# Finer tile orders in the last expert group, attention output transposed four tiles at a time, and routing work moved between steps

**Profiler page.** One profiled execution on the slowest core, in us unless ns is written; L12 is line 12 of the kernel. 1 busy time (PEld: TensorE's weight loads), 2 busy tenths in 40 slices (PEclk: granted clock), 3 DMA queues, 4 the chain that ended last, 5 costly groups with the idle time before them and its releaser, 6 DMA issues.

```text
span 930.8 us, 16602 instructions
## 1 busy us (share of the span) xinstructions
PE 802.5 (86%) x5463; PEld 425.5 (46%) x5463; DVE 465.2 (50%) x1776; ACT 752.4 (81%) x1028; POOL 334.9 (36%) x403
## 2 busy tenths in 40 slices
PE   4398999987688989898889898999889879999992
PEld 3287888766411222222222222322112268888881
DVE  7857322566566475324545545434443457422463
ACT  3347888754499989999899999999999947888881
POOL 2777777445401210010210002100570424776552
PEclk9999999999899999999999999999999979999996
DMA  8523422311101000000000000005111012432424
GB/s 243 139 81 87 138 86 83 100 43 56 49 1 46 1 1 2 1 1 2 1 1 2 1 1 1 2 5 178 38 55 25 30 41 58 127 97 78 150 81 135
DMA packets 65098, 52.78 MB, mean 57 GB/s; under 512 B 7846, under 2 KB 58839, under 8 KB 65008
## 3 DMA queue, kind: packets, MB, share of 16 engines
q1 hardware_dynamic: 55920, 34.73, 13.7%
q0 software_dynamic: 9088, 16.94, 5.6%
HBM read 29.56 MB, written 23.90 MB: 57 GB/s over the span
## 4 chain that ended last, share of the span: by engine, by line
PE 49%; ACT 22%; DVE 15%; issue 11%; POOL 1%; DMA 1%; ACTq 0%; DVEq 0%; POOLq 0%; SPq 0%
ACT arena L1391 22%; PE psum L1472 13%; PE psum L1485 12%; PE psum L1577 9%; PE psum L1563 3%; PE psum L1504 3%; PE psum L1451 2%; PE psum L1539 2%; PE psum L1460 2%; PE psum L1515 1%; DVE oT L1070 1%; DVE X L1023 1%; POOL chosen_y L798 1%; PE psum L1510 1%; PE psum L1534 1%
## 5 line engine op out<-in xcount | busy, mean ns | idle before, releaser
L1391 ACT ACTIVATE arena<-psum 128x1024 f32<-128x1024 f32 x512 | 474.5, 1130 | 27.0 <-PE psum L1563 26.7
L1577 PE MATMUL psum<-arena,V 128*16 128x512 f32 x2048 | 271.8, 603 | 14.3 <-DVE oT L1070 13.8
L790 POOL DMA_INDIRECT sorted_x<-XN,dest x128 | 124.5, 972 | 143.6 <-DVE dest L951 106.1
L1364 ACT ACTIVATE arena<-psum,arena 128x256 f32<-128x256 f32 x312 | 138.1, 473 | 39.1 <-PE psum L1472 38.5
L1472 PE MATMUL psum<-arena 128*128 128x256 f32 x624 | 150.6, 385 | 0.6 <-DVE arena L1040 0.6
L1485 PE MATMUL psum<-arena 128*128 128x256 f32 x624 | 149.4, 383 | 0.0
L1563 PE MATMUL psum<-weights 32*128 32x512 f16 x1024 | 101.9, 388 | 44.0 <-ACT arena L1391 38.8
L798 POOL DMA_INDIRECT chosen_y<-own,y_at x108 | 105.6, 978 | 82.0 <-DVE own L1047 56.5
L1472 PEld LDWEIGHTS psum<-arena 128*128 128x128 f32 x624 | 114.1, 193 | 14.4 <-DVE arena L1040 1.0
L1485 PEld LDWEIGHTS psum<-arena 128*128 128x128 f32 x624 | 114.1, 192 | 13.5
L1563 PEld LDWEIGHTS psum<-weights 32*128 32x128 f16 x1024 | 26.0, 91 | 161.6 <-ACT arena L1391 129.0
(11 more groups left out here) (178 smaller groups left out, 781.1 us busy)
## 6 DMA issues: line engine op xcount, KB each, us to landing
xs<-sorted_x SPq DMA_DIRECT2D x78, 130.0 KB, 2.2
weights<-chosen_y SPq DMA_DIRECT2D x5, 1024.0 KB, 5.3
weights<-in_L_ffn_W_dram SPq DMA_DIRECT2D x2, 2048.0 KB, 8.9
weights<-in_L_ffn_W_dram SPq DMA_DIRECT2D x16, 256.0 KB, 6.5
sorted_x<-zeros SPq DMA_DIRECT2D x23, 130.0 KB, 6.0
X<-in_L_attn_x_dram SPq DMA_DIRECT2D x8, 256.0 KB, 4.5
sorted_x<-XN,dest POOLq DMA_INDIRECT x128, 2.4
weights<-chosen_y SPq DMA_DIRECT2D x1, 2048.0 KB, 8.3
```

The lines of the kernel that those rows point to most:

```text
L790: pool.indirect_dma_start(xs_dram, bass.IndirectOffsetOnAxis(ap=dest[:, k, i:i + 1], axis=0), XN[:, i, :], None).then_inc(scattered[G.g], 16)
L1364: act.activation(hid[:, N % 2, c, :], bank[c][:, 0:ST], ACT.Relu, bias=wbuf[:, N % 2, B1_AT + c:B1_AT + c + 1]).then_inc(relu_done, 1)
L1391: act.activation(probs[:, u % PSLOTS, :], psum[:, at:at + 2, :].rearrange("p b n -> p (b n)"), ACT.Exp, scale=UNSCALE).then_inc(exp_done, 1)
L1577: mm = pe.matmul(bank[6][32 * j:32 * j + VW, :], V[:, b % 2, c, 4 * g + j, :], probs[:, u % PSLOTS, j % 2 * 512:(j % 2 + 1) * 512], start= ...
```

**Starting point.**

| | us |
|---|---|
| median of 3 runs | 934.98 (930.02 to 937.72) |
| the profiled execution | 932.62, span 930.8 |
| PE busy | 802.5 (86%) |
| ACT busy | 752.4 (81%) |
| DVE busy | 465.2 (50%) |
| POOL busy | 334.9 (36%) |

**Task.**

```python
def ffn(x):                       # 8 experts, 2 chosen for each token
    scores = einsum('bsd,de->bse', x, Wr) + br
    topk_idx = top_k(scores, 2)
    weights = softmax(scores on the two chosen experts)
    for i in range(8):
        h = relu(xi @ W1[i] + b1[i])            # 128 -> 512
        out += (h @ W2[i] + b2[i]) * weights[..., i]
def attn(x):
    q, k = rms_norm(proj(Wq)), rms_norm(proj(Wk)); v = proj(Wv)
    return softmax(q k^T * scale) v, heads joined, @ Wo.T
x = x + 0.5 * ffn(layernorm(x))
x = x + attn(layernorm(x))
x = x + 0.5 * ffn(layernorm(x))
```

**Patch.** The second pass has a third level and so four pieces in its last group's plan (DEEP): tiles 0 to 15, 16 to 25, 26 to 29, 30 and 31 are fetched separately, and two of the four stores are issued before the others' fetches or combines end. 22 instead of 24 tiles are combined beside the steps. In attention, four output tiles are transposed together and copied by one instruction (`turn_a4`), every fourth block, and projected by twos (`wo2`) in the two blocks after it; in the blocks that begin with `turn_x`, `evac_o` is put ahead of it. In the first pass the last group's choice (`pick`) moves from ahead of the steps into step 0, and what followed moves by a step; the first rows of the two later groups (LATER) are turned behind that step's products and not ahead of them. Some small tiles share memory with others. Five warming products ahead of the first pass are gone.

```diff
-LEVELS = ((8, 16), (16, 24))
+LEVELS = ((8, 16), (16, 26, 30))
-PARTS = (..., [range(0, 16), range(16, 24), range(24, 28), range(28, 32)])
-LOAD_AT = ((27, None, None, None), (28, 32, None, None))
+PARTS = (..., [range(0, 16), range(16, 26), range(26, 30), range(30, 32)])
+LOAD_AT = ((27, None, None, None), (28, 35, None, None))
+LATER = [(0, FIRST[2].first), (0, FIRST[3].first)]
-CLOSED = 24
+CLOSED = 22
...
+        n = K - 4 - K % 4
+        def out(a, c):
+            turn_a = [("turn_a4", n, a)] if K % 4 == 0 and K >= 4 else []
+            return turn_a, [("wo2", n + 2 * (K % 4) - 2, c)] if K % 4 in (1, 2) and K >= 4 else []
...
         elif prep and k < 4:
-            items = [("turn_x", t, 1)] + evac + turn_o + [("qkv", t, 3), ("qkv", t + 1, 4)] + p[0] + turn_a + p[1]
+            items = evac + [("turn_x", t, 1)] + turn_o + [("qkv", t, 3), ("qkv", t + 1, 4)] + p[0] + turn_a + p[1]
...
-            items = evac + turn_o + [("turn_a", n, 0)] * (K == NB) + [("turn_a", n + 1, 0)] * (n + 1 < NB) + [("wo", n, 0)]
+            items = evac + [("turn_o", K - 1, 0), ("turn_a4", n, 0), ("wo2", n, 0), ("wo2", n + 2, 0)]
...
-              turn(last.quads[:2]) + router(last.quads[:1]) + turn(last.quads[2:]) + router(last.quads[1:]) + pick(last.ph)]
+              turn(last.quads[:2]) + router(last.quads[:1]) + turn(last.quads[2:]) + router(last.quads[1:])]
-    beside = [[places(last), plan(C)[:1], plan(C)[1:], [], plan(last)[:1], plan(last)[1:], [],
+    beside = [[pick(last.ph), places(last), plan(C)[:1], plan(C)[1:], [], plan(last)[:1], plan(last)[1:],
...
+                if (f, n) == (1, 36):
+                    store(0)
             for c in range(len(PARTS[f])):
                 if LOAD_AT[f][c] is None:
                     fetch(c)
+                    if f and c == 3:
+                        store(1)
...
+            store(2)
+            store(3)
...
                 for n in range(NST):
-                    if n + 1 < NST:
+                    if n + 1 < NST and (f, n + 1) not in LATER:
                         turned(n + 1)
                     if n:
                         rows(n - 1)
+                    if (f, n + 1) in LATER:
+                        turned(n + 1)
...
+                elif kind == "turn_a4":
+                    ins = dve.tensor_copy(aT[:, :, :], src.rearrange("p (t d) -> p t d", d=D))
+                elif kind == "wo2":
+                    ins = dve.tensor_tensor(X[:, n:n + 2, :], src[:, 0:2 * D].rearrange("p (t d) -> p t d", d=D),
+                                            X[:, n:n + 2, :], ALU.add)
...
-            pe.wait_ge(routed, FIRST[2].ph + 1)
-            for _ in range(4):
-                pe.matmul(bank[6][:, 0:ST], ident[:, :], warm, start=True, stop=True)
             pe.wait_ge(scattered[1], FIRST[1].scattered)
-            for _ in range(3):
+            for _ in range(2):
                 pe.matmul(bank[6][:, 0:ST], ident[:, :], warm, start=True, stop=True)
```

More of the change, by code:

```diff
@@ L22 @@
 PIECES = 3
+DEEP = 4
 GT = max(max(sizes) for sizes in SIZES)
@@ L32 @@
              for sizes in SIZES)
-LEVELS = ((8, 16), (16, 24))
+LEVELS = ((8, 16), (16, 26, 30))
+DEPTH = max(len(levels) for levels in LEVELS)
 CAP = BATCH * N + ST
@@ L40 @@
 PAD = 16
-SEGS = PIECES * E
+SEGS = DEEP * E
 W2_AT = HID
@@ L66, in __init__ @@
         self.plan = PIECES * f + self.pieces
+        if self.final:
+            self.pieces = len(LEVELS[f]) + 1
         self.first = ENDS[f][g - 1] if g else 0
@@ L85, in whole @@
 def whole(f, t):
-    near, far = LEVELS[f]
-    if t < near:
+    if t < LEVELS[f][0]:
         return ENDS[f][-2] + E
-    if t < far:
-        return 2 * far * P // ST + E - 1 + max(0, STAGE[f][-1].start - far)
+    for level in LEVELS[f][1:]:
+        if t < level:
+            return 2 * level * P // ST + E - 1 + max(0, STAGE[f][-1].start - level)
     return NST
@@ L121 @@
 MAX_BOUND = 60.0
-PARTS = ([range(BT * c, BT * (c + 1)) for c in range(BATCH)], [range(0, 16), range(16, 24), range(24, 28), range(28, 32)])
-LOAD_AT = ((27, None, None, None), (28, 32, None, None))
+PARTS = ([range(BT * c, BT * (c + 1)) for c in range(BATCH)], [range(0, 16), range(16, 26), range(26, 30), range(30, 32)])
+LOAD_AT = ((27, None, None, None), (28, 35, None, None))
 class Plan:
@@ L245, in fast_plan @@
     rnorms = {16: 0, 17: 1, 18: 2, 24: 3, 26: 4, 28: 5, 31: 6}
-    for K in range(NB + 4):
+    for K in range(NB + 1):
         b, k = divmod(K, BLOCKS)
@@ L251, in fast_plan @@
         turn_o = [("turn_o", K - 1, 2)] if 1 <= K <= NB else []
-        out = (lambda a, c: ([("turn_a", K - 4, a)], [("wo", K - 4, c)]) if K >= 4 else ([], []))
+        n = K - 4 - K % 4
+        def out(a, c):
+            turn_a = [("turn_a4", n, a)] if K % 4 == 0 and K >= 4 else []
+            return turn_a, [("wo2", n + 2 * (K % 4) - 2, c)] if K % 4 in (1, 2) and K >= 4 else []
         part = norm(norms[K]) if K in norms else norm(rnorms[K], "rnorm") if K in rnorms else []
@@ L271, in fast_plan @@
             turn_a, wo = out(5, 6)
-            items = [("turn_x", 14, 1)] + evac + turn_o + [("qkv", 14, 3), ("qkv", 15, 4), ("split", 9, None)] + turn_a
+            items = evac + [("turn_x", 14, 1)] + turn_o + [("qkv", 14, 3), ("qkv", 15, 4), ("split", 9, None)] + turn_a
             items += wo + [("sums", 14, None), ("turn_qk", 9, 7), ("sums", 15, None)] + add[0] + rsqrt_of(12, 16)
@@ L313, in fast_plan @@
             items += [("count", B, 7), ("place", B, None)]
-        if K >= NB:
-            n = K - 4
-            turn_o = [(kind, m, 0) for kind, m, _ in turn_o]
-            items = evac + turn_o + [("turn_a", n, 0)] * (K == NB) + [("turn_a", n + 1, 0)] * (n + 1 < NB) + [("wo", n, 0)]
+        if K == NB:
+            items = evac + [("turn_o", K - 1, 0), ("turn_a4", n, 0), ("wo2", n, 0), ("wo2", n + 2, 0)]
         steps = [step for _, _, step in items if step is not None]
@@ L377, in routes @@
     for t in range(CLOSED):
-        beside[1][29 + t // 3 if t < 16 else 35 + (t - 16) // 2].append(("close", t, None))
+        beside[1][29 + t // 3 if t < 16 else 37 + (t - 16) // 3].append(("close", t, None))
     return blocks + beside[0] + beside[1], beside, ahead
 PREFIX = Plan(first_batch(), lambda i, kind, n: 7)
-FAST = Plan(fast_plan(), lambda i, kind, n: 6 + i % 2 if kind in ("turn_a", "wo") and n >= NB - 4 else 7, PREFIX)
+FAST = Plan(fast_plan(), lambda i, kind, n: 6 + i % 2 if kind in ("turn_a4", "wo2") and n >= NB - 4 else 7, PREFIX)
 GENERAL = Plan(general_plan(), lambda i, kind, n: 6 + i % 2, PREFIX)
@@ L485, in build @@
         place = sb("place", [P, GT, E])
-        known = sb("known", [P, 2 + GROUPS, E])
-        bound_i = sb("bound_i", [P, PIECES, E], I32)
-        bound = sb("bound", [P, PIECES + 1, E])
+        known = sb("known", [P, DEPTH + GROUPS, E])
+        bound_i = sb("bound_i", [P, DEEP, E], I32)
+        bound = sb("bound", [P, DEEP + 1, E])
         left = sb("left", [P, SEGS])
@@ L530, in build @@
         sq = sb("sq", [P, 2, 2 * D])
-        ss = sb("ss", [P, BT, 2 * HEADS])
+        ss = w_rows[:, 2:4, :].rearrange("p a (t h) -> p (a t) h", h=2 * HEADS)
         rs = sb("rs", [P, BT, 2 * HEADS])
-        rst = sb("rst", [P, BT, 2 * HEADS])
+        rst = w_rows[:, 0:2, :].rearrange("p a (t h) -> p (a t) h", h=2 * HEADS)
         qh = sb("qh", [P, 2, 2 * D])
@@ L540, in build @@
         att = xt[:, :, :].rearrange("p h (t d) -> p h t d", t=4)
-        aT = sb("aT", [P, 2, P])
+        aT = sb("aT", [P, 4, P])
         att8 = xt[:, :, :].rearrange("p h (t d) -> p (h t) d", t=4)
[L544 to L547, removed]
+        reach = pos_i[:, 0:1].bitcast(F32)
+        power = pos_i[:, 1:2].bitcast(F32)
+        inverse = pos_i[:, 2:3].bitcast(F32)
+        g_scale = pos_i[:, 3:4].bitcast(F32)
         unbounded = sb("unbounded", [P, 1], I32)
@@ L686, in _, with store @@
                 sp.dma_start(part(xs_dram, E * CAP + i * ST), blank).then_inc(spare_in, 16)
+            ov = out.rearrange("b (n p) d -> p (b n) d", p=P)
+            def store(c):
+                at = slice(PARTS[1][c][0], PARTS[1][c][-1] + 1)
+                sp.wait_ge(combined, TILES + at.stop)
+                sp.dma_start(ov[:, at, :], X[:, at, :]).then_inc(out_done, 16)
             def experts(f):
@@ L773, in _ @@
             pool.iota(ecap_i[:, :], pattern=[[CAP, E]], base=0, channel_multiplier=0)
-            pool.iota(etile_i[:, :], pattern=[[0, PIECES], [CAP // ST, E]], base=0, channel_multiplier=0)
+            pool.iota(etile_i[:, :], pattern=[[0, DEEP], [CAP // ST, E]], base=0, channel_multiplier=0)
             link(pool.iota(pos_i[:, :], pattern=[[1, NPOS]], base=0, channel_multiplier=0))
@@ L955, in place_rows @@
                         dve.tensor_tensor(known[:, j, :], rows[:, level - G.start, :], ecap[:, :], ALU.subtract)
-                ins = dve.tensor_tensor(known[:, 2 + G.g, :], rows[:, n, :], ecap[:, :], ALU.subtract)
```

(22 more changed lines are left out.)

**Predicted.** Three stages were taken to matter: the end, attention, where ScalarE sets the pace, and the start of the first expert pass. The sum was 935 - 5 - 6 = 924 us; predicted 924.5 us, range 916 to 933.

**After the run.** New time over old: 0.9896, so faster.

The changed kernel takes 923.71 us (median of 4 runs, 921.77 to 926.38) beside 934.21 before: a ratio of 0.9896 with a 95% interval of 0.9869 to 0.9924, some 10 us faster. The profiled execution took 925.3 us with a span of 923.4; before it was 932.62 and 930.8.

The account below looks back on a forecast made before the run.

Parts of the forecast that it names:

- the attention term: Attention, where ScalarE starves 17.4 us: nine blocks evacuating first give about 0.6 us each, fewer shared-bank passes a little more: 6 us.
- The term at the end: Last fetch, combine and store: six tiles fewer take 4 us off the path, smaller fetch and store perhaps 1: 5 us.
- The last store, counted on for a part: End of the kernel: the smaller last fetch and store together were to save perhaps 1 us more.
- two things in the first expert pass would cancel: Start of first expert pass: products going ahead of a turn against that group's later plan: 0, give or take 3 us.
- by a full 4 us and more: Strongest way to slower: load delayed this much, fourfold turns starving ScalarE about 1 us in 7 blocks, early evacuation giving nothing: 941 us.
- The choice was not what the first turn waited for: Start of the first expert pass: the first turn did not wait for the choice, so the earlier start gains nothing.
- That merging would leave what follows the last exponential about as long: Behind the last exponential: one wide turn, one wide copy and two double products take about as long as before: 0.

**Why the prediction was right, and where it was not.**

The forecast was 924.5 us, made of 5 us at the end, 6 us in attention and nothing at the start; 923.71 was measured. That the total came so close is partly luck: attention gave 4 us more than forecast, and the start took 6 back.

**The main cause of the gain is the order of two copies on VectorE at the beginning of nine attention blocks.** With the evacuation of the value sums put first, and nothing else of the change, the kernel took 926.07 us beside 932.88 (ratio 0.9932, 0.9905 to 0.9959: 6.4 us), and the stretch of exponentials fell from 493.9 to 485.7 us. With all of the change except this, the time was 931.64 us (0.9966, 0.9943 to 0.9989: 3.2 us). The two parts add up to about the 9.7 us of the whole. The mechanism was as forecast: VectorE stood idle for the turned x while the value sums lay ready, TensorE waited for them in order, and ScalarE ran out of scores (26.7 us starved before, 19.6 with this alone, 17.6 with the whole change).

**The size of the attention term was off: 6 us forecast, 10.0 measured in the two profiles.** The forecast took 0.6 us for each of nine blocks and a little for the merging. The early evacuation alone was worth 8.2 us of the stretch, 0.9 a block. Merging the turns and products by fours and twos was worth between 1.4 and 3.4 us of it: with the evacuation late again and the merging kept the stretch was 492.5 us, 1.4 under the kernel before; with the merging alone undone it was 487.3 us, 3.4 over the changed kernel, and the kernel took 928.19 us. That kernel and the one with the early evacuation alone have the same order of work in attention, and their stretches, 487.3 and 485.7 us, still differ by 1.6 us; so the part of the merging is not known more closely.

**The term at the end held: 5 us forecast, 4.6 measured** between the copy of the last rows and the last combine (16.1 to 11.5 us): about 3.9 from six tiles fewer and 0.7 from the smaller fetch. The last store, counted on for a part, became no shorter. With the finer orders undone and the early stores kept, the 16.1 us came back and the kernel took 927.56 us. The forecast did not count the 1.2 us that the second pass lost ahead of it; no more than half of it is put down to the longer plan, and the rest is open.

**The step that failed is that two things in the first expert pass would cancel.** The forecast set the third group's plan, a step later, against a step's products that no longer stand behind that group's first turn, and took the sum as 0, give or take 3 us. Attention began 6.1 us later in the profiled executions. The third group's load came 4.07 us later; the products moved ahead won back 2.0 of it, and TensorE waited 3.47 us for that load in place of 2.02. Behind the wait the clock was low (eight products in 3.41 us, not 1.73), and step 5 began 4.1 us late. With the merging undone, and with the finer orders undone, the plan was as late but the clock behind the wait stayed full, and step 5 began 2.1 and 2.2 us late: that much is left of the 4.07 us, and the rest was the clock. The forecast had named a delay of that load "by a full 4 us and more" on its way to a slower kernel; the delay came, but not the starving by the fourfold turns that stood beside it.

What the forecast left out is that the last group's plan moves too, from 92.1 to 100.7 us. Eight blank stores stand behind it on SyncE, 1.2 us each, and behind those, in the same queue, the load for step 12. TensorE did not wait for that load before; it waits 1.16 us for it after, and step 11's products go from 108.65 to 114.56 us. Of these 5.9 us, 4.5 were lost by step 10; the rest comes with this wait.

With the choice put back ahead of the first step and the rest kept, TensorE did not wait for the third group's load, the last plan ended near 90.5 us, step 11 ran at 107.78 us and the kernel took 919.57 us, 4.1 us less than the changed kernel. The interval of that run (ratio 0.9856, 0.9809 to 0.9903) overlaps the changed kernel's, so the times alone do not show it. The waits do: in the five profiles with the choice in step 0, TensorE waits 3.5 to 3.8 us for the third group's load and the last instruction of the last plan begins at 98.0 to 100.8 us; in the three with the choice ahead it waits 0 to 2.1 us, though two of them still turn those rows ahead of the products, and the plan's last instruction begins at 90.4 to 94.4 us. The first exponential separates them less, at 250.9 to 254.5 us and at 245.5 to 251.5. No run undid the later turns of the two groups alone.

**"The choice was not what the first turn waited for" held for the kernel before, for a reason that was not given.** Warming products were running on TensorE when the choice ended, 4.5 us of them from 55.64 us on. With five of the seven gone the first turn came 2.7 us sooner, but step 0's first products then ran at the low clock, 3.41 us in place of 1.73, and step 1 began at 65.79 us against 65.78: nothing was won by then. Once the warming is gone the choice does hold up VectorE's copy of the first turned rows, which began at 59.46 us with the choice put back and at 58.02 with the whole change. Putting all seven warming products back made the changed kernel 926.29 us, not faster, so the clock of step 0 is not what the first pass lost. That merging would leave what follows the last exponential about as long held to half a microsecond: 3.9 us after, 4.4 before.

**What to carry to other kernels.**

Where an engine in the middle serves a bound one, order its list by what is ready first and who waits: an instruction that waits for a later product holds up one whose input is complete, and swapping two items in two lines was worth about two thirds of this change (6.4 of 9.7 us). When a planning step is moved later, set its delay in us against what is moved ahead of the wait (here 4.07 against 2.0), and follow everything that is queued behind its result, on the issuing engine as well, to the first consumer that has no slack. A total that comes out right can hide two wrong terms; compare the two traces point by point, from the start.

**What the runs showed of the hardware.**

TensorE's clock in the first pass differed between executions of the same instructions. The windows view (start and end, busy time of PE, PEld, DVE, ACT, POOL, then granted clock, DMA share, GB/s), first of the kernel before:

```profile
80.00:90.00 10.00, 10.00 (x53) 8.65 (x52) 7.84 (x32) 8.38 (x16) 7.59 (x8) 1.00 0.42 113
```

then of the kernel before with the evacuation first in attention, the same program up to there:

```profile
80.00:90.00 10.00, 9.86 (x43) 8.21 (x44) 5.71 (x27) 6.39 (x12) 7.67 (x8) 0.83 0.43 108
```

and of the kernel after:

```profile
80.00:90.00 10.00, 6.71 (x22) 5.50 (x23) 1.42 (x6) 2.91 (x6) 7.56 (x9) 0.66 0.47 121
```

In the last TensorE waited 3.47 us, until 83.29, for the third group's load and then ran eight products in 3.41 us that take 1.73 at the full clock, 2.4 GHz; 0.66 is the mean of a stretch spent partly at 1.2 GHz. In the second, too, the clock was low behind such a wait, of 2.12 us, where in the first eight products took 1.73 us behind one of 2.02. Nor does the longer wait always lower the clock: with the merging undone TensorE waited 3.58 us at the same place, and the products behind it took 1.73:

```profile
80.00:90.00 10.00, 6.58 (x35) 5.77 (x36) 3.44 (x16) 4.98 (x9) 7.56 (x9) 1.00 0.54 134
```

The first and the second are one program up to attention, and their first exponentials came at 247.8 and 251.5 us. So a single profile cannot place a difference of some 3 us in this pass.

The Trainium skill, "TensorE: Matmul & The Clock Gate", Part 1, says that the throttled state is the default, that activity releases it, and that the point of release varies from run to run; with the last of these the windows agree, with 1.00 and 0.83 for the same program. No run here isolates the other two.

SyncE needed about 1.2 us for each of eight stores of 130 KB whose address it first read into a register (the first was issued at 101.47 us, the eighth at 109.66), so the eight in front of a load take longer than two steps of 3.9 us.
